# Spreading the routing weights over the partitions: eight DMA broadcasts, or one row and GpSimd

### What does this kernel compute?

```python
def fused(x):                                   # x: (4, 1024, 128) f32
    xn = layernorm(x)
    return x + attn(xn) + ffn(xn)

def attn(xn):                                   # 16 heads of 8 columns
    k, v, q = split(xn @ w_in)
    weights = softmax(q @ k.T / sqrt(8) + relative_bias)
    a, g = split((weights @ v) @ w_gate + b_gate)
    return a * sigmoid(g)

def ffn(x):                                     # 8 experts, 2 of them for each token
    probs = softmax(x @ router_w.T)
    topk_w, sel = top_k(probs, 2)
    combine = (one_hot(sel, 8) * topk_w[..., None]).sum(axis=1)   # (tokens, 8)
    h = einsum('td,eid->tei', x, w1)
    y = h[..., 256:] * silu(h[..., :256])
    return einsum('tei,ehi,te->th', y, w2, combine)
```

### Which lines change?

The 32 rows of `comb_rows` go in one transfer from SBUF to partition 0 of `comb_all` (16 KB), with no DRAM buffer. Ahead of each expert's first unit GpSimd copies that expert's row from partition 0 to all 128 partitions, in place, with `partition_broadcast`. The eight broadcasts by DMA are gone from SyncE's queue, and the transfers behind them stand earlier in it.

```diff
--- before.py
+++ after.py
@@ -51,7 +51,6 @@
     q_parts = nc.dram_tensor("q_parts", (H, NPART, HD, Q), BF16).ap()
     k_parts = nc.dram_tensor("k_parts", (H, HD, NPART, S), BF16).ap()
     bias_dram = nc.dram_tensor("bias_rel", (HCOL, REL), F32).ap()
-    comb_dram = nc.dram_tensor("comb_rows", (E * QT, P), F32).ap()
 
     with ExitStack() as ctx:
         def sb(name, shape, dt=F32):
@@ -169,8 +168,8 @@
         s_re = sem("router_exp")
         s_ct = sem("comb_transposed")
         s_cc = sem("comb_copied")
-        s_cst = sem("comb_stored")
-        s_ca = [sem(f"comb_broadcast{e}") for e in range(E)]
+        s_cst = sem("comb_in_one_row")
+        s_cb = sem("comb_broadcast")
         s_rel = sem("distances_ready")
         s_bl = [sem(f"bias_loaded{i}") for i in range(BIAS_BUF)]
         s_g = sem("gate_done")
@@ -207,10 +206,6 @@
             sp.dma_start(qs[0:KC, h % ROWS, :], qsrc).then_inc(s_rl[h % ROWS], 16)
             sp.dma_start(ks[0:KC, h % ROWS, :], ksrc).then_inc(s_rl[h % ROWS], 16)
 
-        def load_comb(sp, e):
-            src = comb_dram[e * QT:(e + 1) * QT, :].rearrange("r p -> (r p)").partition_broadcast(P)
-            sp.dma_start(comb_all[:, e, :], src).then_inc(s_ca[e], 16)
-
         def load_bias(sp, h):
             src = bass.AP(bias_dram.tensor, h * REL, [[1, P], [1, BW]])
             sp.dma_start(bias[:, h % BIAS_BUF, :], src).then_inc(s_bl[h % BIAS_BUF], 16)
@@ -256,9 +251,15 @@
             nc.vector.scalar_tensor_tensor(out=yu[:, u % YU_BUF, :], in0=gsig[:, :], scalar=0.5, in1=ps[:, B_UP, :],
                                            op0=ALU.mult, op1=ALU.mult).then_inc(s_y, 1)
 
+        def spread_comb(pool, e):
+            pool.wait_ge(s_cst, 16)
+            nc.gpsimd.partition_broadcast(comb_all[:, e, :], comb_all[0:1, e, :], channels=P).then_inc(s_cb, 1)
+
         def weight(pool, u):
+            if u % 2 == 0:
+                spread_comb(pool, u // 2)
             pool.wait_ge(s_y, u + 1)
-            pool.wait_ge(s_ca[u // 2], 16)
+            pool.wait_ge(s_cb, u // 2 + 1)
             if u >= 2:
                 pool.wait_ge(s_dn, u - 1)
             nc.gpsimd.tensor_tensor(y[:, u % 2, :], yu[:, u % YU_BUF, :], comb_all[:, u // 2, :],
@@ -749,21 +750,16 @@
                     load_bias(sp, h)
                     if h + 1 < ROWS:
                         load_rows(sp, h + 1)
-                    load_comb(sp, h + 1)
 
 
                 sp.wait_ge(s_cc, 1)
-                sp.dma_start(comb_dram, comb_rows[:, :]).then_inc(s_cst, 16)
+                sp.dma_start(comb_all[0:1, :, :], comb_rows[:, :]).then_inc(s_cst, 16)
                 sp.dma_start(q_parts.rearrange("h n d t -> n h d t")[2], part(0, 2)).then_inc(s_pst, 16)
                 sp.dma_start(k_parts.rearrange("h d n t -> (h d) n t"), parts_k[:, :, :]).then_inc(s_pst, 16)
-                sp.wait_ge(s_cst, 16)
-                load_comb(sp, 0)
                 sp.wait_ge(s_pst, 16 * (NPART + 1))
                 load_rows(sp, 1)
                 load_bias(sp, 1)
-                load_comb(sp, 1)
                 load_rows(sp, 2)
-                load_comb(sp, 2)
                 for h in range(2, BIAS_BUF - 1):
                     load_first_bias(h)
                 for k in range(LAST):
@@ -772,8 +768,6 @@
                             load_max(h)
                         if h == 0:
                             load_first_bias(BIAS_BUF - 1)
-                            for e in range(BIAS_BUF + 1, E):
-                                load_comb(sp, e)
                             sp.dma_start(wg[:, :], w_gate).then_inc(s_late, 16)
                             for n in range(2):
                                 sp.dma_start(bg[:, :, n, :],
```

### What did one profiled run look like?

The page is one execution under the profiler, slowest core; times in us unless marked ns, Lnnn a source line. Parts: engine busy times, 40 slices in busy tenths (PEclk is TensorE's granted clock), DMA queues, the critical chain, the costliest instruction groups (busy, mean ns, idle before and its releaser), DMA issues.

```text
span 203.5 us, 4615 instructions; the slowest of 8 cores (200.2 to 203.5 us)
## 1 busy us (share of the span) xinstructions
PE 172.6 (85%) x1573; PEld 87.9 (43%) x1573; DVE 168.6 (83%) x451; ACT 135.7 (67%) x213; POOL 140.7 (69%) x148
## 2 busy tenths in 40 slices
PE   4389958794943979999999999999999879779993
PEld 4353844461520434454444544444444324324562
DVE  5788886864860799999999999999899999999913
ACT  5794542410111486898888988889899797798921
POOL 8903957225840978899999999999898878882000
PEclk9958995899995799999999999999999999999999
DMA  4996249589996033415153251541523500000001
GB/s 113 183 328 236 56 100 282 70 189 245 242 208 208 14 95 95 133 55 180 30 166 120 69 180 31 166 138 58 183 87 108 175 9 4 0 4 0 3 0 53
DMA packets 10493, 23.48 MB, mean 115 GB/s; under 512 B 1496, under 2 KB 5372, under 8 KB 10342
## 3 DMA queue, kind: packets, MB, share of 16 engines
q1 hardware_dynamic: 10470, 23.19, 40.7%
HBM read 21.26 MB, written 1.65 MB: 113 GB/s over the span
## 4 chain that ended last, share of the span: by engine, by line
PE 47%; DMA 14%; DVE 12%; POOL 4%; issue 3%; SPq 2%; ACT 2%; POOLq 0%; DVEq 0%; ACTq 0%
PE ps L890 12%; PE ps L875 12%; PE ps L853 9%; DVE biased_s L1000 6%; DMA qs<-mT 6%; DMA comb_all<-comb_rows 5%; PE ps L272 4%; POOL z L820 3%; DMA k_parts<-parts_k 3%; DVE negmax L1008 2%; DVE z L1018 2%; PE ps L222 2%; PE ps L223 2%; PE ps L221 2%; PE ps L903 1%
## 5 line engine op out<-in xcount | busy, mean ns | idle before, releaser
L820 POOL TENSOR_TENSOR z<-st,bias 128x512 f32<-128x512 f32 x70 | 88.8, 1281 | 16.7 <-ACT st L1089 16.3
L1000 DVE CUSTOM_DVE_ANT_0 biased_s<-ps,bias 128x512 f32<-128x512 f32 x128 | 82.7, 685 | 17.9 <-PE ps L853 15.2
L1096 ACT ACTIVATE pT<-z 128x1024 f32<-128x1024 f32 x64 | 67.3, 1060 | 0.4 <-DVE z L1018 0.2
L1089 ACT COPY st<-ps 128x512 f32<-128x512 f32 x70 | 39.4, 584 | 25.1 <-PE ps L875 24.6
L853 PE MATMUL ps<-ks,qs 126*128 126x512 bf16 x128 | 42.5, 393 | 6.2 <-DVE negmax L1000 5.6
L875 PE MATMUL ps<-qs,ks 128*128 128x512 bf16 (+1 forms) x128 | 39.6, 391 | 6.9 <-DMA qs<-mT 6.2
L890 PE MATMUL ps<-pT,vu 128*32 128x128 f32 x1024 | 41.0, 278 | 0.0
L1018 DVE TENSOR_TENSOR z<-ps,bias 128x512 f32<-128x512 f32 x58 | 38.7, 686 | 1.2 <-PE ps L875 1.2
L890 PEld LDWEIGHTS ps<-pT,vu 128*32 128x32 f32 x1024 | 24.2, 109 | 16.5 <-issue 13.7
L264 POOL TENSOR_TENSOR y<-yu,comb_all 128x512 f32<-128x512 f32 x16 | 20.4, 1278 | 13.6 <-DMA comb_all<-comb_rows 13.0
L853 PEld LDWEIGHTS ps<-ks,qs 126*128 126x128 bf16 x128 | 11.5, 100 | 35.8 <-DVE negmax L1000 23.1
(11 more groups left out here) (121 smaller groups left out, 164.5 us busy)
## 6 DMA issues: line engine op xcount, KB each, us to landing
bias<-bias_rel SPq DMA_DIRECT2D x16, 704.0 KB, 5.5
ks<-k_parts SPq DMA_DIRECT2D x15, 144.0 KB
bias<-w1T SPq DMA_DIRECT2D x4, 512.0 KB, 10.0
comb_all<-comb_rows SPq DMA_DIRECT2D x8, 256.0 KB, 11.3
qs<-q_parts SPq DMA_DIRECT2D x15, 72.0 KB
w2s<-w2T SPq DMA_DIRECT2D x1, 1024.0 KB, 9.6
k_parts<-parts_k SPq DMA_DIRECT2D x1, 768.0 KB, 6.0
x_keys<-x_k SPq DMA_DIRECT2D x2, 256.0 KB, 5.4
```

The costliest lines, as they stand in the source:

```text
L820: nc.gpsimd.tensor_tensor(z[:, k % Z_BUF, n, :], st[:, at % ST_BUF, :], bias[:, (k // QT) % BIAS_BUF, off:off + Q], ALU.add).then_inc(s_ga, 1)
L1000: nc.vector.tensor_tensor_reduce(biased_s[:, n, :], ps[:, n, :], bias[:, h % BIAS_BUF, off:off + 512], -1.0, HIGHEST, ALU.add, ALU.min, ne ...
L1089: nc.scalar.copy(st[:, at % ST_BUF, :], ps[:, key_bank(i // 2) + i % 2, :]).then_inc(s_mvd, 1)
L1096: nc.scalar.activation(pT[:, k % PT_BUF, :, :], z[:, k % Z_BUF, :, :], ACT.Exp).then_inc(s_e, 1)
```

### How fast was the old version?

| | |
|---|---|
| median of 3 runs | 205.99 us (205.45 to 208.54) |
| profiled execution, span of the slowest core | 203.5 us (the cores: 200.2 to 203.5) |
| TensorE matmul busy | 172.6 us, 85% |
| VectorE busy | 168.6 us, 83% |
| ScalarE busy | 135.7 us, 67% |
| GpSimd busy | 140.7 us, 69% |
| DMA | 23.48 MB, of it 2 MB `comb_all<-comb_rows` in 8 transfers |

### What did the forecast say?

From 30 to 65 us it took the DMA queue and chain of waits, not any engine, as the bound: 206.0 - 5.7 (shorter queue) + 1.2 (added GpSimd broadcasts) = 201.5 us, range 197.5 to 207.0 us.

### Faster or slower?

Run time went up by 48.7%.

The changed kernel takes 306.14 us (median of 4 runs, 304.51 to 307.17) against 205.72 us before, measured beside it. The ratio is 1.4866, with a 95% interval of 1.4804 to 1.4928: half as much time again.

A forecast was written before the change was run, and what follows sets the result against it.

The forecast's parts named there:

- What bounds the stretch from 30 to 65 us, and what the shorter DMA queue gives back in it: From 30 to 65 us: no engine limits, the DMA queue delays the first head's maxima; removing 1.31 MB gives 5.7 us.
- What a broadcast costs by itself: On GpSimd: one broadcast guessed at 0.7 us, with a two-input multiply's 1.28 us as upper bound.
- What the spreads add: GpSimd's eight added broadcasts: four early ones free, four in the steady loop 0.3 us each, 1.2 us in all.
- That the first four fall where GpSimd waits anyway, and so cost nothing: Before the steady loop: the first four GpSimd broadcasts fit into its existing waits, adding 0 us.
- The slack of 1.4 us in 17 us: Steady loop: GpSimd, busy 18.36 of 20 us, has about 1.4 us spare per broadcast, mostly hiding it.
- The strongest way to the other side: Steady loop: broadcasts dear, perhaps through code loading, 3.8 us each; four overrun by 9.6 us, 209.9 us; slower by over 2%: 0.15.

### Why was the prediction wrong?

The main cause of the slowdown is that GpSimd changes its code for every broadcast and changes it back for the arithmetic behind it. The changed kernel, with eight such trips, took 306.14 us; the same eight broadcasts in one batch took 216.28 us, in two batches 229.21 us, and with a fill in place of each broadcast the kernel took 202.78 us. With every broadcast issued twice in a row, still eight trips, it took 311.21 us. That is some 13 us for each trip: some 6 us of idle GpSimd ahead of the broadcast and some 7 us behind it, in the trace of the changed kernel 49.4 and 61.1 us over the eight, while its span grew by 99.2 us. The built program has an instruction named `PseudoReloadLibraryIndex` in each of these gaps: 16 in the changed kernel, 2 and 4 with one and two batches, none there in the kernel before or with the fills.

Point by point:

- **What bounds the stretch from 30 to 65 us, and what the shorter DMA queue gives back in it: right. As a gain of the whole kernel: too large.** I had said that the first head's maxima wait behind 1.31 MB of routing broadcasts, worth 5.7 us. With the broadcasts by DMA gone and a cheap fill in the place of GpSimd's, the first product that needs the maxima started 6.05 us earlier on the slowest core, and 6.4 us earlier on the mean of eight. I took all of that for the time, though, and it isn't: the mean span fell by 4.4 us, the slowest core's by 2.6 us, and the measured time by 2.15 us (204.93 to 202.78). Without the stalls, and with the fills in, the change was worth 1.0%. The fills add 4.2 us of work on GpSimd; how much of the missing gain went on them, and where the remainder went, wasn't separated.
- **What a broadcast costs by itself: right in size.** I guessed 0.7 us with 1.28 us as an upper bound. It is 0.80 us alone, and a batch of eight has one in every 0.68 us.
- **What the spreads add: the step that failed.** I charged 0.3 us for each of the four late ones and nothing for the four early ones, 1.2 us in all, since I priced them by the nearest row of another GpSimd operation, as if they could stand between two of them. In truth the gaps ahead of the eight and behind them sum to 110.5 us. The slack of 1.4 us in 17 us, which was to hide a late spread, stood against a trip of some 13 us.
- **That the first four fall where GpSimd waits anyway, and so cost nothing: failed too.** Before the change GpSimd waited 4.79 us there for the first DMA broadcast and 6.10 us for the next. The change of code needed 5.72 us ahead of the first broadcast and 11.97 us behind it, and the first multiplication started at 52.92 instead of 39.39 us.
- **The strongest way to the other side: right in kind, wrong in size.** I named code that GpSimd must load for an operation that the kernel had not used, but priced it at 3.8 us for a spread and only for the four late ones, and came to 209.9 us. It is about 13 us, and for all eight. I had thought of loading as something that comes with a first use; what decides is that the arithmetic in between needs its own code again. The Trainium skill, "GPSIMD Engine Reference", section 2.1 (Instruction dispatch), says that GpSimd's routines can be loaded at run time, and that the first call to a freshly loaded one pays about 6 us with no instruction in the profile. By that rule, one trip for each expert costs 8 x 6 = 48 us (an estimate from the page) on the way in alone. The trace agrees on the way in, with 5.7 to 6.1 us in seven of the eight gaps and 8.15 us in the other, 49.4 us in all; on the way back it has gaps too, of 6.9 to 7.2 us and once 11.97 us, 61.1 us in all.

Why nothing hides the trip: the unit's second-layer product stands in TensorE's order between the score products, so when the weighted tile is late, TensorE stops, and soon everything does. From 161.3 to 168.1 us of the changed kernel no engine had any work. TensorE's granted clock was 0.54 there, near the lower of its two levels (1.2 and 2.4 GHz), after which its products ran slower: 896 ns on average for the second-layer product against 622 ns before. With the fills, and so without the gaps, it took 624 ns, so the slower clock comes with the gaps. TensorE's busy time over the whole kernel rose from 172.6 to 191.1 us; what part of that lengthened the kernel wasn't measured by itself.

What stays open: what GpSimd does in a gap. That the reload instructions make the gaps rests on their name, on their place in the program, and on the time going by their number over six kernels. The trace has no record of a load, and the instruction queues' packets are the same 12 and 11 before and after.

### What carries over to other kernels?

Before an operation that the kernel hasn't used yet goes to GpSimd, look at what stands beside it there: broadcasts between elementwise operations cost about 13 us for each there-and-back, a broadcast beside a broadcast 0.7 us. The built program shows the price ahead of a run: count its `PseudoReloadLibraryIndex` instructions, two for each trip. If broadcasts are needed, do all of them together, best where GpSimd has a pause of that length that nobody waits for (no run here had such a place); ahead of the first unit, even one batch left the kernel 5.5% slower than eight DMA broadcasts. And don't take a gain read from one stage for the whole kernel's: 6.4 us earlier at 62 us of 203 was 2.15 us at the end.

### What did the runs show of the hardware that I had not expected?

- GpSimd's gap on the way back from a broadcast is longer than the one on the way in, 6.8 to 7.1 against 5.8 to 5.9 us in the steady loop of the changed kernel and of the one with two batches.
- Some gaps early in the kernel are longer still: 11.97, 9.88 and 10.19 us behind the first broadcast or batch of three kernels, with DMA at a share of 0.42 to 0.55 there, against 6.93 us with DMA idle. With every broadcast issued twice, the first way in took 10.65 us at a DMA share of 0.62. But DMA alone doesn't settle it: in the changed kernel the first way in took 5.72 us at a share of 0.59. What lengthens a gap was not tested.
- The first reload of the program, for library 0 ahead of GpSimd's first `IOTA`, has a gap of no more than 0.3 us; the 16 others have 5.7 us and more.
- `partition_broadcast` of 512 f32 to 128 partitions takes 0.80 us, and the second of two dependent ones follows at once: 1.69 us for both.
